# Overflow tokens of each expert in blocks of 64, with a two-pass down projection

## What was changed

Tokens of an expert beyond its first 128 go to blocks of 64 (one more block for each further 64), which run before the expert's full block. In such a block the activations' high part stands in columns 0 to 63 and their remainder in columns 64 to 127 of one operand, so the down projection takes two passes. The remainder rows of each bank are then copied to `fold` by ScalarE and added to rows 0 to 63 by VectorE. Gather, turns, gate and up are as before. The routing arithmetic is extended for the new places, and GpSimd fills 19 spare blocks of `y_dram`, not 11.

```diff
-MAX_BLOCKS = NODES * TOP // P + EXPERTS - 1
+H = P // 2
+MAX_BLOCKS = EXPERTS + 4 * NODES * TOP // (4 * H + H + 1)
+        fold = sb("fold", [H, F], F32, moe)
-                for j in range(max(EXPERTS + 2 * p - 2, EXPERTS), min(EXPERTS + 2 * p, MAX_BLOCKS)):
+                for j in range(max(EXPERTS + 3 * p - 3, EXPERTS), min(EXPERTS + 3 * p, MAX_BLOCKS)):
                     pool.wait_ge(out_lo, (j - EXPERTS) // 2 + 1)
                     pool.dma_start(y_dram[j], x[0:P, :]).then_inc(y_fill, 16)
-            def body(e, j, last):
-                def load(pieces):
-                    if last:
-                        refill(e, pieces, P_EXP)
+            def half_split(j, half):
+                act.wait_ge(aT_done, 2 * j + half + 1)
+                a.activation(actT[:, 0, 2 * half:2 * half + 2, 0:H],
+                             bank[2 + half][:, 0:256].rearrange("p (c n) -> p c n", c=2)[:, :, 0:H], ACT.Copy).then_inc(aT_hi, 1)
+
+            def half_body(j):
 
                 silu_gate(j, 0)
-                load((0, 1))
+                evict(j)
+                half_split(j, 0)
+                x_next(j, 0)
+                silu_gate(j, 1)
+                x_next(j, 1)
+                half_split(j, 1)
+                for o in range(2):
+                    act.wait_ge(y_half, 2 * j + o + 1)
+                    a.activation(fold[:, 512 * o:512 * o + 512], bank[6 + o][H:P, :], ACT.Copy).then_inc(fold_in, 1)
+
+            def full_body(e, j):
...
@@ -1063,9 +1081,11 @@
 
                 dve.wait_ge(count_done, 1)
                 count = bank[5][:, NE:NE + EXPERTS]
-                step(v.tensor_scalar(nblk[:, 0], count, float(P), 1.0, ALU.is_gt, ALU.add))
-                step(v.scalar_tensor_tensor(out=nblk[:, 1], in0=count, scalar=float(2 * P), in1=nblk[:, 0],
-                                            op0=ALU.is_gt, op1=ALU.add))
+                step(v.tensor_scalar(nblk[:, 1], count, float(P), 1.0, ALU.is_gt, ALU.add))
+                for n in (P + H, P + 2 * H, P + 3 * H):
+                    step(v.scalar_tensor_tensor(out=nblk[:, 1], in0=count, scalar=float(n), in1=nblk[:, 1],
+                                                op0=ALU.is_gt, op1=ALU.add))
+                step(v.tensor_scalar(nblk[:, 0], nblk[:, 1], float(-P), None, ALU.mult))
                 full = [P, EXPERTS + 1, EXPERTS]
                 pre = cmp_b[:, 0:(EXPERTS + 1) * EXPERTS].rearrange("p (i j) -> p i j", j=EXPERTS)
                 step(v.tensor_tensor(pre, lower[:], nblk[:, 1].unsqueeze(1).to_broadcast(full), ALU.mult))
@@ -1073,9 +1093,21 @@
                 v.tensor_copy(blk_i[:, 0], first_f[:])
                 v.tensor_scalar(blk_i[:, 1, 0:EXPERTS], first_f[:, 1:EXPERTS + 1], 1.0, None, ALU.subtract)
                 p3 = place.rearrange("p (t e) -> p t e", t=T)
-                step(v.scalar_tensor_tensor(out=p3, in0=first_f[:, 0:EXPERTS].unsqueeze(1).to_broadcast([P, T, EXPERTS]),
-                                            scalar=float(P), in1=bank[5][:, 0:NE].rearrange("p (t e) -> p t e", t=T),
-                                            op0=ALU.mult, op1=ALU.add))
+                rank_in = bank[5][:, 0:NE]
+                skipped, moved = rt[:, 4], rt[:, 5]
+                wide = [P, T, EXPERTS]
+                step(v.tensor_scalar(skipped, rank_in, float(P + H), None, ALU.is_ge))
+                for n in (P + 2 * H, P + 3 * H):
+                    step(v.scalar_tensor_tensor(out=skipped, in0=rank_in, scalar=float(n), in1=skipped, op0=ALU.is_ge,
+                                                op1=ALU.add))
+                step(v.scalar_tensor_tensor(out=skipped, in0=skipped, scalar=float(H), in1=rank_in, op0=ALU.mult,
+                                            op1=ALU.add))
+                m3 = moved.rearrange("p (t e) -> p t e", t=T)
+                step(v.scalar_tensor_tensor(out=m3, in0=rank_in.rearrange("p (t e) -> p t e", t=T), scalar=float(P),
+                                            in1=nblk[:, 0].unsqueeze(1).to_broadcast(wide), op0=ALU.is_ge, op1=ALU.mult))
+                step(v.tensor_tensor(moved, moved, skipped, ALU.add))
+                step(v.tensor_scalar(nblk[:, 0], first_f[:, 1:EXPERTS + 1], float(P), float(-P), ALU.mult, ALU.add))
+                step(v.tensor_tensor(p3, m3, nblk[:, 0].unsqueeze(1).to_broadcast(wide), ALU.add))
                 step(v.tensor_tensor(prod, kth, p3.unsqueeze(2).to_broadcast([P, T, TOP, EXPERTS]), ALU.mult))
                 step(v.tensor_reduce(row_f[:].rearrange("p (t k) -> p t k", t=T), prod, AX_X, ALU.add))
...
+            def half_split(j, half):
+
+                dve.wait_ge(aT_hi, 2 * j + half + 1)
+                at = actT[:, 0, 2 * half:2 * half + 2, :]
+                rest(at[:, :, H:P], bank[2 + half][:, 0:256].rearrange("p (c n) -> p c n", c=2)[:, :, 0:H],
+                     at[:, :, 0:H]).then_inc(aT_lo, 1)
+
+            def half_body(j):
 
                 gated(j, 0)
-                load((0, 1))
+                half_split(j, 0)
+                x_split(j + 1, 0)
+                gated(j, 1)
+                x_split(j + 1, 1)
+                half_split(j, 1)
+                for o in range(2):
+                    at = bank[6 + o][0:H, :]
+                    dve.wait_ge(fold_in, 2 * j + o + 1)
+                    v.tensor_tensor(at, at, fold[:, 512 * o:512 * o + 512], ALU.add).then_inc(y_done, 1)
+
+            def full_body(e, j):
...
@@ -1500,33 +1549,39 @@
                     if c == 5:
                         turn(j, 0)
 
-            def down(e, i):
+            def down(e, i, full):
                 wait_piece(pe, e, C + i)
                 for o in range(2):
                     w = slice(512 * o, 512 * o + 512)
-                    ins = mm3(bank[6 + o][:], actT[:, 0, i, :], actT[:, 1, i, :], hi(P_EXP + C + i)[:, w],
-                              lo(P_EXP + C + i)[:, w], i == 0, i == IC - 1)
+                    w_hi, w_lo = hi(P_EXP + C + i)[:, w], lo(P_EXP + C + i)[:, w]
+                    if full:
+                        ins = mm3(bank[6 + o][:], actT[:, 0, i, :], actT[:, 1, i, :], w_hi, w_lo, i == 0, i == IC - 1)
+                    else:
+                        mm(bank[6 + o][:], actT[:, 0, i, :], w_hi, start=(i == 0), stop=False)
+                        ins = mm(bank[6 + o][:], actT[:, 0, i, :], w_lo, start=False, stop=(i == IC - 1))
                     if i == IC - 1:
-                        ins.then_inc(y_done, 1)
+                        ins.then_inc(y_done if full else y_half, 1)
                     elif i == IC - 2 and o:
                         ins.then_inc(exp_used, 1)
 
-            def down_first(e, j):
+            def down_first(e, j, full=True):
                 pe.wait_ge(y_out, j + 1)
                 pe.wait_ge(aT_lo, 2 * j + 1)
-                down(e, 0)
-                down(e, 1)
-
-            def down_second(e, j):
+                down(e, 0, full)
+                down(e, 1, full)
+
+            def down_second(e, j, full=True):
                 pe.wait_ge(aT_lo, 2 * j + 2)
-                down(e, 2)
-                down(e, 3)
+                down(e, 2, full)
+                down(e, 3, full)
 
             def body(e, j, last):
                 second_half(e, j, True)
-                down_first(e, j)
+                if last:
+                    pe.sem_inc(y_half, 2)
+                down_first(e, j, last)
```

More of the change, by code:

```diff
@@ L231, in program @@
         aT_done, aT_hi, aT_lo = sem("aT_done"), sem("aT_hi"), sem("aT_lo")
+        y_half, fold_in = sem("y_half"), sem("fold_in")
         y_done, y_out, y_free = sem("y_done"), sem("y_out"), sem("y_free")
@@ L710, in refill @@
                     a.activation(hi(dst + k), raw_of(r), ACT.Copy).then_inc(hi_done, 1)
-            def body(e, j, last):
-                def load(pieces):
-                    if last:
-                        refill(e, pieces, P_EXP)
-                silu_gate(j, 0)
-                load((0, 1))
+            def half_split(j, half):
[3 more added lines that the diff above has]
+            def half_body(j):
+                silu_gate(j, 0)
+                evict(j)
[8 more added lines that the diff above has]
+            def full_body(e, j):
+                silu_gate(j, 0)
+                refill(e, (0, 1), P_EXP)
                 evict(j)
@@ L721, in body @@
                 x_next(j, 0)
-                load((2, 3))
+                refill(e, (2, 3), P_EXP)
                 silu_gate(j, 1)
                 x_next(j, 1)
-                load((4, 5))
+                refill(e, (4, 5), P_EXP)
                 aT_split(j, 1)
[L727 to L732, removed]
+                refill(e, (6, 7, 8, 9), P_EXP)
+                act.wait_ge(exp_used, j + 1)
+                refill(e, (10,), P_EXP)
+                act.wait_ge(y_done, 2 * j + 4)
+                refill(e, (11,), P_EXP)
+                act.sem_inc(fold_in, 2)
             def last_body(j):
@@ L752, in _ @@
```

(47 more changed lines are left out.)

## What the kernel has to compute

```python
scores = sigmoid(xf @ gate_w.T)                 # 384 tokens, 16 experts
sfc = scores + gate_bias
# the 2 best of 4 groups of experts, then the 4 best experts inside them
_, topk_idx = top_k(masked, 4)
topk_w = 2.5 * normalised scores of the 4
hg = einsum('nh,eih->nei', xf, Wg)              # h 1024, i 512
hu = einsum('nh,eih->nei', xf, Wu)
act = silu(hg) * hu
y = einsum('nei,ne,ehi->nh', act, cw, Wd)       # cw: the 4 weights of a token, else 0
shared = silu(xf @ Ws_g.T) * (xf @ Ws_u.T) @ Ws_d.T
return xf + y + shared
```

## Where the time went without the edit

| what | before |
|---|---|
| median of 3 runs | 800.81 us (800.09 to 801.12) |
| the profiled execution's own time | 800.72 us |
| its span in the trace | 799.1 us |
| TensorE (PE) busy | 778.5 us, 97% of the span |
| VectorE (DVE) busy | 570.5 us, 71% |
| ScalarE (ACT) busy | 449.7 us, 56% |
| share of TensorE in the chain that ended last | 93% |
| blocks stored (`y_dram` from `y_sb`) | 20 |
| granted TensorE clock, mean | 0.998 |

### One profiled run, no edit

How to read it: one execution, slowest core, us unless ns; L and a number is a source line. 1 busy time by engine, 2 the same in 40 slices (tenths; PEclk the granted TensorE clock), 3 DMA queues, 4 the chain that set the end, 5 groups by cost and what they waited for, 6 DMA issues and landing times.

```text
span 799.1 us, 12981 instructions
## 1 busy us (share of the span) xinstructions
PE 778.5 (97%) x4041; PEld 674.8 (84%) x4042; DVE 570.5 (71%) x900; ACT 449.7 (56%) x691; POOL 212.0 (27%) x241
## 2 busy tenths in 40 slices
PE   3999999999999999899999999999999999999998
PEld 3997899989999887899988888888888888888886
DVE  6876744657777766697345947999999894798467
ACT  4532433356766744634335846888887884687430
POOL 4465455422234220007100100111221110012043
PEclk9999999999999999999999999999999999999999
DMA  6543333423334333238855967999999996799147
GB/s 247 188 133 112 127 123 119 158 80 106 109 129 158 107 117 117 111 106 304 328 185 171 353 264 252 390 412 409 405 400 410 401 406 242 256 397 367 57 150 271
DMA packets 52119, 183.36 MB, mean 229 GB/s; under 512 B 8092, under 2 KB 8364, under 8 KB 51908
## 3 DMA queue, kind: packets, MB, share of 16 engines
q1 hardware_dynamic: 41364, 146.52, 49.9%
q0 software_dynamic: 10720, 36.38, 12.2%
HBM read 168.60 MB, written 20.03 MB: 236 GB/s over the span
## 4 chain that ended last, share of the span: by engine, by line
PE 93%; DVE 4%; DMA 1%; issue 1%; ACT 0%; SPq 0%; DVEq 0%; ACTq 0%
PE bank L1184 29%; PE bank L1185 28%; PE bank L1186 28%; PE bank L1428 2%; PE bank L1287 2%; PE bank L1276 2%; PE bank L1468 1%; PE bank L1191 1%; DMA res<-x 1%; DVE stats L961 0%; DMA raw<-weights 0%; PE bank L1197 0%; DVE res L957 0%; DVE ring L770 0%; DVE ring_tail L770 0%
## 5 line engine op out<-in xcount | busy, mean ns | idle before, releaser
L770 DVE TENSOR_TENSOR ring<-raw_more,ring 128x1024 fp32r<-128x1024 f32 x132 | 152.9, 1219 | 8.2 <-ACT ring L710 8.2
L1184 PE MATMUL bank<-ring,xgT 128*128 128x512 f32 x320 | 131.3, 410 | 0.0
L710 ACT ACTIVATE ring<-raw_more 128x1024 fp32r<-128x1024 f32 x124 | 124.7, 1060 | 5.4 <-PE bank L1186 5.1
L1185 PE MATMUL bank<-ring,xgT 128*128 128x512 f32 x320 | 126.7, 396 | 0.0
L1186 PE MATMUL bank<-ring,xgT 128*128 128x512 f32 x320 | 126.5, 395 | 0.0
L1184 PE MATMUL bank<-ring,ring_tail 128*128 128x384 f32 x352 | 120.7, 343 | 0.3 <-DVE dup_junk L836 0.3
L1186 PE MATMUL bank<-ring,ring_tail 128*128 128x384 f32 x352 | 117.9, 335 | 0.0
L1185 PE MATMUL bank<-ring,ring_tail 128*128 128x384 f32 x352 | 117.8, 335 | 0.0
L770 DVE TENSOR_TENSOR ring<-raw,ring 128x1024 fp32r<-128x1024 f32 x84 | 99.3, 1223 | 13.0 <-ACT ring L520 6.7
L770 DVE TENSOR_TENSOR ring_tail<-raw,ring_tail 128x1024 fp32r<-128x1024 f32 x56 | 74.3, 1331 | 21.1 <-ACT ring_tail L520 20.9
L492 POOL DMA_DIRECT2D y_dram<-y_sb x20 | 11.5, 576 | 276.8 <-ACT y_sb L688 276.8
(11 more groups left out here) (214 smaller groups left out, 1466.6 us busy)
## 6 DMA issues: line engine op xcount, KB each, us to landing
raw<-weights SPq DMA_DIRECT2D x140, 512.0 KB, 4.4
raw_more<-weights SPq DMA_DIRECT2D x132, 512.0 KB, 5.9
y_dram<-y_sb POOLq DMA_DIRECT2D x20, 512.0 KB, 6.9
y_dram<-x POOLq DMA_DIRECT2D x11, 512.0 KB, 3.7
res<-x SPq DMA_DIRECT2D x3, 512.0 KB, 4.1
xn_dram<-rows POOLq DMA_DIRECT2D x3, 512.0 KB, 2.9
out<-res SPq DMA_DIRECT2D x6, 256.0 KB, 4.8
mask_dram<-edge_w,edge_at POOLq DMA_INDIRECT x48
```

The lines of the kernel that those rows point to most:

```text
L710: a.activation(hi(dst + k), raw_of(r), ACT.Copy).then_inc(hi_done, 1)
L770: return v.tensor_tensor(dst, src, f32(high), ALU.subtract)
L1184: mm(ps, l_hi, r_hi, start=start, stop=False)
L1185: mm(ps, l_hi, r_lo, start=False, stop=False)
```

## A guess before measuring

The prediction took TensorE to bound the expert stage and summed 800.8 - 7.4 (dropped pass) + 0.7 (last block) + 1.0 (routing) = 795.1 us, range 793.0 to 811.5 us.

## On the chip

| what | before | after |
|---|---|---|
| median of 4 runs | 800.76 us (800.09 to 801.12) | 795.96 us (794.61 to 797.28) |
| span of the profiled execution | 799.1 us | 792.8 us (its own time 794.61) |
| TensorE matmuls in the trace | 4,041 | 4,009 |
| TensorE busy | 778.5 us | 769.3 us |
| blocks stored | 20 | 20 |

A forecast was written before the change was run, and what follows sets the result against it.

The forecast's parts named there:

- TensorE bounds the expert stage; a pass is worth the distance between starts: Expert stage, short blocks' down projection: 8 matmuls fewer per block at 0.23 us, 1.86 us a block, 7.4 us for four.
- Four blocks stay four: Expert stage: the four experts with a second block each need only one short block, so 7.4 us is saved.
- the way to the other side: Expert stage: one expert has over 192 tokens, a fifth short block of 16.2 us runs, about 811 us; chance of slower 0.30.
- The fold is hidden behind the next block's gate matmuls: After a short block's last matmul: two copies and two adds, about 2.5 us, hidden as eviction is wanted 7 us later.
- 0.7 us at the last block: After the last half block: ScalarE and VectorE start the 16 shared-activation splits later, 0.7 us allowed.
- About 1 of the routing's 2 us reaches TensorE: Routing, ahead of a product TensorE needs: ten more VectorE steps of about 0.2 us, about 1.0 us of it reaching TensorE.

## Afterwards

### Why the prediction was right, and which term was too small

The direction, the time (795.1 us forecast, 795.96 measured) and the main mechanism held; as a change, 5.7 us less was forecast and 3.8 by the ratio or 4.8 by the medians was measured. The step that failed is the price of the new routing, put at 1.0 us where it cost 2.2. The range of 793.0 to 811.5 us had to hold a fifth block too, so that the time lies in it says little. The main cause of the gain is the dropped third pass of the down projection in four extra blocks, 8 matmuls each on an engine that was never idle in the expert stage before. Leaving out that pass alone in the kernel before shortened the expert stage from 362.8 to 355.4 us, and putting a third pass back into the changed kernel brought it from 356.2 to 363.7 us. The new routing gives 2.2 us of this back, and a wait of TensorE at the last block some 0.7 to 0.9.

**TensorE bounds the expert stage; a pass is worth the distance between starts: held.** The prediction priced a dropped matmul at 0.23 us, the distance to the next start, not at its recorded 0.40 us. The estimate of 7.4 us is what was measured (7.4 and 7.5). By the recorded durations it would have been 12.6 us (32 x 0.395). The Trainium skill, in "Perfetto Trace Analysis", section "Identifying the Most-Contended Engine", says that matmul busy time is not a good measure of how close a kernel is to roofline, because pipelined instructions look smaller in the trace. The trace here agrees that busy time misleads, but the other way round: a row's 0.395 us is more than the 0.233 us to the next start. The Trainium skill's page "TensorE: Matmul & The Clock Gate", section "Wait — 56ns, not 53.3ns?", gives 215.7 ns from start to start for back-to-back matmuls of 512 columns at 2.4 GHz. By that figure of the page, 32 x 0.2157 would be an estimate of 6.9 us. Here, with a weight load ahead of each matmul, the distance was 233 ns, and the measurement decides.

**Four blocks stay four: held.** That an expert might have over 192 tokens, and need a fifth short block, was the way to the other side. The trace after shows 20 stored blocks and eight `fold` copies, so it did not come to pass. The rows of before that the prediction used do not show the counts, so that it came out this way was luck; to a faster kernel the prediction gave 0.66.

**The fold is hidden behind the next block's gate matmuls: held.** Copies and adds took 1.9 us (about 2.5 forecast), from 423.31 to 425.23 us in the first short block, whose last matmul started at 423.34, and gate matmuls followed without a gap. ScalarE and VectorE:

```profile
423.31 1.08 ACT L731 ACTIVATE fold<-bank 64x512 f32<-64x512 f32 x2 [3.92 <-PE bank L1561]
424.41 0.38 ACT L695 ACTIVATE act_s<-bank 128x256 f32<-128x256 f32 x1
424.69 2.00 ACT L713 ACTIVATE ring<-raw 128x1024 fp32r<-128x1024 f32 x2
426.59 0.58 ACT L690 ACTIVATE y_sb<-bank 128x512 f32<-128x512 f32 x1
```

```profile
423.94 1.29 DVE L1182 TENSOR_TENSOR bank<-bank,fold 64x512 f32<-64x512 f32 x2 [4.22 <-ACT fold L731]
425.14 0.41 DVE L1150 TENSOR_TENSOR act_r<-bank,act_s 128x256 f32<-128x256 f32 x1
```

TensorE wanted the evicted banks only at its next down projection, at 430.3 us. With the third pass back and all else of the change in place, the expert stage was just 0.9 us longer than before, so blocks, fold and split operand together cost no more than that in it.

**0.7 us at the last block: held in place, and near in size.** The prediction allowed this without a working, so the size is luck. Behind the last short block ScalarE and VectorE, held by the fold, start the shared activations' splits later, and the last block's down projection gets its operand (`actT`) late. VectorE finishes it at 750.79 us (750.37 and 0.42). TensorE started its matmul before at 749.78, would have gone on 0.23 later, at about 750.0, and starts at 750.89. By the starts that is 0.9 us lost; the row counts 0.71 from the recorded end of the matmul before. VectorE, then TensorE:

```profile
744.56 1.29 DVE L1182 TENSOR_TENSOR bank<-bank,fold 64x512 f32<-64x512 f32 x2 [4.22 <-ACT fold L731]
...
746.09 1.95 DVE L788 TENSOR_TENSOR ring<-rows,ring 128x384 fp32r<-128x384 f32 x4
748.49 1.97 DVE L788 TENSOR_TENSOR ring<-rows,ring 128x384 fp32r<-128x384 f32 x4 [0.44 <-ACT ring L758]
750.37 0.42 DVE L788 TENSOR_TENSOR actT<-bank,actT 128x256 fp32r<-128x256 f32 x1
```

```profile
749.78 0.40 PE L1235 MATMUL bank<-ring,xgT 128*128 128x512 f32 x1
750.89 0.47 PE L1233 MATMUL bank<-ring,actT 128*128 128x512 f32 x1 [0.71 <-issue]
```

The row names "issue" as the releaser, but the times of the two engines show which instruction it was. With the third pass left out of the kernel before, without blocks of 64 or fold, TensorE had no such wait. The fold alone was not taken out, so that it is the fold that holds the splits is read from the order of the rows.

**About 1 of the routing's 2 us reaches TensorE: wrong, all of it does.** This term was sized at half, and the prediction gave no reason for the half. VectorE's stretch from the first block count to the product behind the routing grew from 3.13 us (354.18 to 357.31) to 5.41 us (352.24 to 357.65), by 2.3 us, and the shared projections grew from 70.8 to 73.0 us, by 2.2. Ten unused VectorE steps of the new routing's shapes, put into the routing of the kernel before, cost the same 2.2 us by the medians (1.3 to 3.3 by the interval), and its shared projections lasted 72.9 us. The idle 1.71 us of VectorE a little later look like slack that could swallow part. They are none: after the change they are still there, 1.70 us, only later with respect to the projections. VectorE before, then after (`raw` is where a weight piece lands, `ring` holds its two parts, `rows` the products):

```profile
354.18 0.17 DVE L1066 TENSOR_SCALAR nblk<-bank 128x16 f32<-128x16 f32 x1
...
357.31 0.55 DVE L1006 TENSOR_TENSOR rows<-bank,sig 128x384 f32<-128x384 f32 x1
357.77 4.62 DVE L770 TENSOR_TENSOR ring<-raw,ring 128x1024 fp32r<-128x1024 f32 x4
364.10 1.23 DVE L770 TENSOR_TENSOR ring<-raw,ring 128x1024 fp32r<-128x1024 f32 x1 [1.71 <-ACT ring L520]
```

```profile
352.24 0.17 DVE L1084 TENSOR_SCALAR nblk<-bank 128x16 f32<-128x16 f32 x1
...
355.60 0.21 DVE L1108 TENSOR_TENSOR rt<-rt 128x48 f32<-128x48 f32 x1
355.84 0.17 DVE L1109 TENSOR_SCALAR nblk<-first_f 128x16 f32<-128x16 f32 x1
356.05 0.21 DVE L1110 TENSOR_TENSOR rt<-rt,nblk 128x48 f32<-128x48 f32 x1
...
357.65 0.55 DVE L1024 TENSOR_TENSOR rows<-bank,sig 128x384 f32<-128x384 f32 x1
358.12 4.62 DVE L788 TENSOR_TENSOR ring<-raw,ring 128x1024 fp32r<-128x1024 f32 x4
364.45 1.23 DVE L788 TENSOR_TENSOR ring<-raw,ring 128x1024 fp32r<-128x1024 f32 x1 [1.70 <-ACT ring L523]
```

VectorE waits there for ScalarE's split, ScalarE for a weight load, and the load for a raw buffer that VectorE's own splits behind the routing set free. The first of these four splits started at 357.77 us before and 358.12 after; the next weight load was issued 1.40 and 1.39 us later (359.17 and 359.51), and ScalarE started on it 3.84 us after that in both (363.01 and 363.35). The ScalarE row after shows the middle of that loop:

```profile
363.35 1.06 ACT L523 ACTIVATE ring<-raw 128x1024 fp32r<-128x1024 f32 x1 [4.86 <-DMA raw<-weights]
```

What delays VectorE delays the loads, and the idle time moves along. TensorE, which in this kernel may fill a PSUM bank again only when the product has read it, then waits twice for a product, 1.79 and 0.60 us (0.38 before):

```profile
358.26 0.45 PE L1233 MATMUL bank<-ring,ring_tail 128*128 128x384 f32 x1 [1.79 <-DVE rows L1024]
...
367.45 0.45 PE L1233 MATMUL bank<-ring 128*128 128x384 f32 x1 [0.60 <-DVE rows L1024]
```

Moving the first of these products ahead of the routing in the changed kernel took away its wait, but the second wait grew to 2.01 us and the kernel became no faster (ratio to before 0.9976, 0.9964 to 0.9988). Its shared projections lasted 72.3 us, so of the 2.2 us about 1.5 stayed: it is the chain of splits and loads that is late. Whether the delay can be hidden by moving the splits themselves ahead was not tried.

With the term at its measured size the sum is 800.8 - 7.4 + 0.7 + 2.2 = 796.3 us, against 795.96; with 0.9 for the last block it is 796.5. As a ratio the forecast was 0.9929 (795.1 / 800.8), just outside the measured 0.994 to 0.9964; the mended sum gives 0.9944, inside it.

### What to carry to other kernels

On an engine that is full, price removed instructions at the distance between starts, and everything added beside it only where its result is wanted last. An idle gap on a side engine is slack only if what it waits for does not depend on that engine's own earlier work; follow the releaser once round (split, load, buffer) before subtracting the gap. Small serial steps in a routing or setup phase can cost their full length where a buffer loop runs through the same engine: here 2.3 us of steps cost 2.2.

### What the runs showed of the hardware that was not expected

With the third pass put back into the changed kernel, the granted clock fell after a TensorE wait of only 1.78 us. Windows of that kernel (stretch, length, busy us of PE, PEld, DVE, ACT and POOL, granted clock, DMA share, GB/s):

```profile
355.00:360.00 5.00, 3.22 (x19) 2.90 (x18) 4.52 (x20) 1.97 (x2) 0.58 (x1) 1.00 0.43 138
360.00:365.00 5.00, 5.00 (x22) 5.00 (x21) 4.12 (x4) 0.48 (x2) 4.35 (x3) 0.66 0.56 197
365.00:372.00 7.00, 7.00 (x42) 7.00 (x41) 6.21 (x6) 4.83 (x7) 5.51 (x5) 1.00 0.98 251
```

In the 5 us after the wait the mean was 0.66 and only 22 matmuls were started, where 5 us without a fall hold about 30; the two levels are 1.2 and 2.4 GHz, so part of the stretch ran at the lower one. The shared projections lasted 73.6 us (330.17 to 403.80), only 0.6 more than in the changed kernel, whose later wait of 0.60 us is not in this one's rows. In the profiled execution of the changed kernel the same wait of 1.79 us was followed by a clock of 1.00. Earlier, at 325 us, all six profiled kernels have a TensorE wait of 2.14 or 2.15 us; the clock between 320 and 330 us was 0.83 in four of these executions, the kernel before's among them, and 1.00 in the changed kernel's and in that of the kernel before with ten unused steps. Mean clocks of whole executions were 0.995, 0.998, 1.0 and 1.0 for the changed kernel, with the two lower ones the slower (796.69 and 797.28 us, against 794.61 and 795.23). So the same wait is followed by a lower clock in some executions and not in others, and can then cost more than its length. What decides it was not settled.
